# Loading queries by chunk and keys by head, and moving VectorE's inverse and division ahead of its copies

### What is the reference?

```python
h = relu(layernorm(x));  x = x + layer0(h, adj)
h = relu(layernorm(x));  x = x + layer1(h, adj)
# layer 0
q, k, v = heads(h @ Wq + bq), heads(h @ Wk + bk), heads(h @ Wv + bv)
scores = q @ k.T / sqrt(32) + beta * adj
scores = where(adj > 0, scores, -9e15)
out = softmax(scores) @ v
# layer 1
a = q @ k.T * 384 ** -0.5 + adj
a = where(all(a == 0, axis=-1), -inf, a)
out = nan_to_num(softmax(a)) @ v @ Wo.T + bo
```

### Which lines change?

Queries are loaded for all four heads of one chunk at a time (four transfers with rows of 1 KB), once the scores that used the chunk's old ones are made. Keys stay by head, four transfers each. TensorE waits for the queries at the first row of a chunk and for the keys at the first row of a head. On VectorE the inverse moves from row 3 to row 2 of a chunk, and inverse and division both stand ahead of the copies of that pass of the loop. The order of one semaphore's allocation changes, and the attention stage of layer 1 clears the semaphores of that of layer 0 at its start.

```diff
-INVERT_AT = 3
+INVERT_AT = 2
 DIVIDE_AT = 2
...
-        QK_IN = 16 * 8
+        QK_IN = 16 * 4
...
-            def load_qk(r, j):
-                heads = slice(j * HD, (j + 1) * HD)
+            def load_q(r, c):
+
+                columns = slice(c * CHUNK, (c + 1) * CHUNK)
                 for row, part in enumerate((0, 0, 1, 1)):
-                    sp.dma_start(q_st[row * HD:(row + 1) * HD, j].bitcast(F32), scratch.q[r, part, heads, :]).then_inc(qk_loaded[j], 16)
+                    sp.dma_start(q_st[row * HD:(row + 1) * HD, :, columns].bitcast(F32),
+                                 scratch.q[r, part, :, columns].rearrange("(j f) n -> f j n", j=HG)).then_inc(q_loaded[c], 16)
+
+            def load_k(r, j):
+
                 for row, part in enumerate((0, 1, 0, 1)):
-                    sp.dma_start(k_st[row * HD:(row + 1) * HD, j].bitcast(F32), scratch.k[r, part, heads, :]).then_inc(qk_loaded[j], 16)
+                    sp.dma_start(k_st[row * HD:(row + 1) * HD, j].bitcast(F32), scratch.k[r, part, j * HD:(j + 1) * HD, :]).then_inc(k_loaded[j], 16)
...
-            load_qk(0, 0)
+            load_q(0, 0)
+            load_k(0, 0)
             load_adj(0, 0)
...
             for j in range(1, HG):
-                load_qk(0, j)
+                load_k(0, j)
             for q in range(2, NT):
                 load_adj(0, q)
+            for c in range(1, CHUNKS):
+                load_q(0, c)
             load_v(0)
             load_v(1)
             for cc in range(LAST_CHUNK):
                 r, c = cc // CHUNKS, cc % CHUNKS
                 b = r // KD
+
+                if cc and (c == 0 or r + 1 < GROUPS):
+                    sp.wait_ge(scored, cc * CT)
+                    load_q(r if c == 0 else r + 1, (c - 1) % CHUNKS)
                 for j in range(HG):
                     if c == CHUNKS - 1 and r + 1 < GROUPS:
                         sp.wait_ge(scored, r * TILES + c * CT + (j + 1) * QT)
-                        load_qk(r + 1, j)
+                        load_k(r + 1, j)
...
-                if x >= TRAIL:
-                    copy_half(x - TRAIL, 0)
-                    copy_half(x - TRAIL, 1)
+
                 cc = x // CT
                 if x % CT == INVERT_AT and cc:
                     invert(cc - 1)
                 if x % CT == DIVIDE_AT and 2 <= cc < LAST_CHUNK:
                     divide(cc - 2)
+                if x >= TRAIL:
+                    copy_half(x - TRAIL, 0)
+                    copy_half(x - TRAIL, 1)
...
             divide(LAST_CHUNK - 2)
-            invert(LAST_CHUNK - 1)
             divide(LAST_CHUNK - 1)
...
+                if t % CT == 0:
+                    pe.wait_ge(q_loaded[t // CT], QK_IN * (r + 1))
                 if t < CT and t % QT == 0:
-                    pe.wait_ge(qk_loaded[j], QK_IN * (r + 1))
+                    pe.wait_ge(k_loaded[j], QK_IN * (r + 1))
...
-    attend(nc, 0, adj, ident, beta, scratch, spent)
+    spent = attend(nc, 0, adj, ident, beta, scratch, spent)
     project(nc, 1, x, ident, wq1, wk1, wv1, None, None, bv1, scratch)
-    attend(nc, 1, adj, ident, beta, scratch, ())
+    attend(nc, 1, adj, ident, beta, scratch, spent)
```

More of the change, by code:

```diff
@@ L124, in project @@
         consts_in = m.sem("consts_in")
-        x_loaded = m.sem("x_loaded")
         x_free = m.sem("x_free")
@@ L151, in project @@
         v_stored = [m.sem(f"v_stored{i}") for i in range(2)]
+        x_loaded = m.sem("x_loaded")
         N_CONSTS = 4 + (3 if layer == 0 else 1)
@@ L425, in attend @@
         ident_loaded = m.sem("ident_loaded")
-        qk_loaded = [m.sem(f"qk_loaded{j}") for j in range(HG)]
+        q_loaded = [m.sem(f"q_loaded{c}") for c in range(CHUNKS)]
+        k_loaded = [m.sem(f"k_loaded{j}") for j in range(HG)]
         adj_loaded = [m.sem(f"adj_loaded{q}") for q in range(NT)]
@@ L752, in _ @@
                 values(LAST_CHUNK - 1, kt)
+    return m.sems
 def attend_guarded(nc, adj_in, ident_in, scratch):
```

### What does the profiler show before the change?

One profiled execution on the slowest core, in us unless ns is written; L12 is line 12 of the kernel. 1 busy time (PEld: TensorE's weight loads), 2 busy tenths in 40 slices (PEclk: granted clock), 3 DMA queues, 4 the chain that ended last, 5 costly groups with the idle time before them and its releaser, 6 DMA issues. The chain is left out here.

```text
span 3899.9 us, 89071 instructions
## 1 busy us (share of the span) xinstructions
PE 3689.2 (95%) x31752; PEld 2896.6 (74%) x31752; DVE 3175.2 (81%) x5938; ACT 2963.7 (76%) x5392; POOL 713.7 (18%) x291
## 2 busy tenths in 40 slices
PE   7997799999999999999699979999999999999968
PEld 6886577777777777777588867777777777777758
DVE  5665699999989989989566669989989999999955
ACT  3323699999999999999222259999999999999941
POOL 0000671634434251610000000000000000000025
PEclk9998899999999999999799989999999999999989
DMA  5566334434535244442577755344344444352438
GB/s 193 225 238 218 121 107 138 111 117 110 147 85 155 82 145 107 124 111 68 193 284 277 279 172 145 104 127 117 121 141 112 121 110 137 95 154 75 109 118 291
DMA packets 261912, 573.74 MB, mean 147 GB/s; under 512 B 58961, under 2 KB 140785, under 8 KB 261521
## 3 DMA queue, kind: packets, MB, share of 16 engines
q1 hardware_dynamic: 248354, 513.52, 42.3%
q0 software_dynamic: 13168, 55.05, 4.3%
HBM read 391.40 MB, written 176.96 MB: 146 GB/s over the span
## 5 line engine op out<-in xcount | busy, mean ns | idle before, releaser
L635 DVE CUSTOM_DVE_ANT_0 rows_attend<-s_ps_attend,bias_attend 128x1024 f32<-128x1024 f32 x1536 | 1834.1, 1212 | 76.8 <-POOL bias_attend L571 26.3
L595 ACT ACTIVATE rows_attend<-rows_attend,neg_max_attend 128x1024 f32<-128x1024 f32 x1536 | 1781.2, 1160 | 34.2 <-DVE neg_max_attend L635 34.2
L720 PEld LDWEIGHTS t_ps_attend<-ident_attend,rows_attend 128*128 128x128 f32 x12288 | 1409.5, 141 | 334.8 <-issue 98.1
L720 PE MATMUL t_ps_attend<-ident_attend,rows_attend 128*128 128x128 f32 x12288 | 1620.8, 275 | 17.6 <-DVE probs_attend L479 16.4
L479 ACT COPY probs_attend<-t_ps_attend 128x512 f32<-128x512 f32 x1920 | 1117.6, 582 | 189.2 <-PE t_ps_attend L720 174.0
L707 PE MATMUL s_ps_attend<-k_st_attend,q_st_attend 128*128 128x512 f32 x3072 | 1098.9, 439 | 76.3 <-DMA k_st_attend<-k_parts 65.5
L479 DVE COPY probs_attend<-t_ps_attend 128x512 f32<-128x512 f32 x1152 | 792.0, 688 | 243.2 <-PE t_ps_attend L720 243.2
L734 PE MATMUL o_ps_attend<-probs_attend,v_attend 128*32 128x256 f32 x12288 | 743.7, 383 | 1.8 <-DVE out_t_attend L649 1.8
L734 PEld LDWEIGHTS o_ps_attend<-probs_attend,v_attend 128*32 128x32 f32 x12288 | 361.4, 110 | 337.4 <-issue 140.5
L707 PEld LDWEIGHTS s_ps_attend<-k_st_attend,q_st_attend 128*128 128x128 f32 x3072 | 466.4, 192 | 117.6 <-DMA k_st_attend<-k_parts 80.7
L362 PE MATMUL unit_ps_project<-h_t_project,w_parts_project 128*128 128x512 f32 x1728 | 423.8, 400 | 0.0
(11 more groups left out here) (46 smaller groups left out, 1364.7 us busy)
## 6 DMA issues: line engine op xcount, KB each, us to landing
q_st_attend<-q_parts SPq DMA_DIRECT2D x768, 128.0 KB, 2.7
k_st_attend<-k_parts SPq DMA_DIRECT2D x768, 128.0 KB, 3.1
bias_attend<-in_adj SPq DMA_DIRECT2D x128, 512.0 KB, 7.4
q_parts<-parts_project SPq DMA_DIRECT2D x48, 1024.0 KB, 3.9
k_parts<-parts_project SPq DMA_DIRECT2D x48, 1024.0 KB, 3.9
x_project<-in_x POOLq DMA_DIRECT2D x18, 1536.0 KB, 7.5
v_rows<-v_out_project SPq DMA_DIRECT2D x32, 768.0 KB, 4.3
v_attend<-v_rows SPq DMA_DIRECT2D x48, 512.0 KB, 3.4
```

The costliest lines, as they stand in the source:

```text
L595: nc.scalar.activation(rows[:, n % 4], rows[:, n % 4], ACT.Exp, bias=neg_max[:, n // TILES % 2, t:t + 1], scale=-1.0, accum_out=row_sums[: ...
L635: nc.vector.tensor_tensor_reduce(out=rows[:, n % 4], in0=s_ps[:, n % 2], in1=bias[:, b % 2, q], scale=-1.0, scalar=BIG, op0=ALU.add, op1=A ...
L720: last = nc.tensor.transpose(t_ps[:, (2 * n + half) % T_BANKS, k * P:(k + 1) * P], rows[:, n % 4, half * HALF + k * P:half * HALF + (k + 1 ...
```

### How fast was the old version?

| what | value |
|---|---|
| median of 3 runs | 3900.16 us (3894.28 to 3900.51) |
| the profiled execution's own time | 3901.47 us |
| its span | 3899.9 us |
| TensorE (PE) busy | 3689.2 us, 95% |
| VectorE (DVE) busy | 3175.2 us, 81% |
| ScalarE (ACT) busy | 2963.7 us, 76% |
| granted clock, 480 to 1880 us | 1.00 |
| VectorE, one inverse and its transpose | 0.19 and 0.21 us |
| VectorE, one division (L649) | 0.41 us |
| query loads and key loads | 768 each of 128.0 KB |

### What was expected?

TensorE was taken to bound the kernel where the change acts, almost never idle in the attention stages, so only its waits count. Sum: 3900 - 30 - 27 - 6 = 3837 us, range 3805 to 3868.

### What happened to the run time?

Run time went down by 1.7%.

The changed kernel takes 3831.81 us (median of 4 runs, 3830.55 to 3833.92), the kernel before 3898.07 us beside it: a ratio of 0.9831, with a 95% interval of 0.9819 to 0.9843. That is 66 us, faster, as forecast (3837 us). The profiled execution's span is 3830.5 us.

A forecast was written before the change was run, and what follows sets the result against it.

The forecast's parts named there:

- 30 us at the rows before the value products: Score row before a chunk's first value products: inverse and division moved into VectorE's gap save 0.18 us in some 170 chunks.
- 27 us at the changes of group: Score waiting for keys at 46 group borders: four transfers per head, queries loaded earlier, save 0.5 to 0.65 us each.
- 6 us at the starts of the layers: Layer starts: second head's keys issued sooner give back some 6 us; chunk 1's queries may take part back.
- The feared way to the slow side: SyncE's queue: 1 KB query runs delay inverse's round trip and division, value products wait 0.2 us per chunk; 3940 us; slower 0.03.

### Why was the prediction right?

The forecast was 3837 us, made of three gains, 30 us at the rows before the value products, 27 us at the changes of group and 6 us at the starts of the layers; 3831.8 us was measured against 3898.1 us. The main cause of the 66 us is that two waits of TensorE, the engine that is busy almost all of an attention stage, went away. VectorE's inverse of the sums no longer stands ahead of an addition that TensorE waits for (the new order alone: 3856 us), and the keys of a group's fourth head are no longer issued last in a full queue (the new loads alone: 3872 us). The two gains, 41 and 25 us, add up to the whole within intervals of 8 to 9 us.

- **A gap of VectorE is filled, and a late addition comes sooner: right in kind, off in size and in its parts.** The forecast was 0.18 us in 170 chunks, 30 us, by moving inverse and division into an idle gap of VectorE ahead of a copy. The score behind that addition also started the following one 0.03 us late, and nearly every chunk had it: 14.95 us fell to 14.74 us, 37 us in the trace. Expected was that the copy slips by 0.15 us and the addition comes 0.5 us sooner. The copy did not slip, and the addition came 0.32 us sooner, because the addition before it cannot start ahead of its own scores. For the same reason it is the inverse that counts: moved alone it brought chunks to 14.74 us (3867 us in all), the division alone to 14.85 us (3874 us). The step that missed was to count the division's 0.41 us as if all of it delayed that addition: 0.1 us of it did, and none on top of the inverse.
- **Keys wait because they are issued late: right.** 27 us was forecast, 31.7 us came out of the excess in the trace, that is of the time over steady chunks, nearly all of it at the changes of group (35.1 to 3.4 us) and 28 us with the loads changed alone (to 6.7 us). The forecast put 20 us of the 65.5 us waited for keys at the starts of the layers; it was 42.3 us there, in 8 waits, and 23.2 us at the changes of group, in 33. That did not enter its 27 us, which came from the wait at single changes, 0.5 to 0.65 us each. With the fourth head's loads merely put ahead of the divisor's in the old queue, same bytes and transfers, waits for keys fell from 65.5 us in 41 waits to 31.3 us in 5, though the kernel lost 192 us to the divisor that now came late. The forecast did not see that the earlier division helps here too: with VectorE's new order alone the excess fell from 35 to 26 us, while with the inverse alone it stayed at 36 us, as the store that waits for the division stands ahead of keys in the queue.
- **The starts give back 6 us: right in sum.** The second head's keys were to be issued sooner, ahead of most of the other loads. The starts gave back 8.4 us, 8.1 of them in layer 0. In layer 1 a shorter wait for the second head's keys (6.46 to 3.31 us) was eaten by a wait for the queries of chunk 1, now behind the adjacency rows:

```profile
2252.51 2.08 PE L722 MATMUL s_ps_attend<-k_st_attend,q_st_attend 128*128 128x512 f32 x4 [3.31 <-DMA k_st_attend<-k_parts]
...
2267.50 0.80 PE L722 MATMUL s_ps_attend<-k_st_attend,q_st_attend 128*128 128x512 f32 x2 [4.25 <-DMA q_st_attend<-q_parts]
```

- **What was not foreseen: 7.9 us given back outside the attention stages.** From layer 0's last score to layer 1's first it takes 434.1 us where it was 427.7. The matmuls of layer 1's projection take TensorE 363.9 us in it where they took 360.9 us, and the granted clock stands at 0.5 for 3.4 us at 1906 and again at 1954 us, each time after TensorE had been partly idle, which the kernel before does not show. The loads alone had 430.7 us without these two places, the change with keys in halves 433.4 us with them, and the five kernels with the old loads 427.7 to 429.0 us. So the loss stands only in kernels with the new loads; why was not tried and stays open.
- **The feared way to the slow side did not come.** Queries in rows of 1 KB, issued in every chunk, were to hold up the sums' round trip through memory and the division behind it, for 3940 us. Their median landing is 2.9 us where it was 2.7, and with VectorE's new order steady chunks run at 14.74 us with them and with the old loads alike.

A transfer takes SyncE 0.42 us to issue (median of 768), which is little beside the 3.1 us until its keys land, yet 41 issues over 20.8 us, in a chunk of 14.95 us, made the last keys late. The Trainium skill, page "DMA: Bandwidth & Descriptors", section "Issuing engines are not separate DMA queues", says that issuing from several engines "will only save the time on the sequencer it takes to initiate the DMA, which is usually small relative to the DMA itself". Per transfer the trace agrees; over the queue it differs, and here the queue's time decided. The Trainium skill, page "DMA: Bandwidth & Descriptors", section "Rules for kernel authors", advises to coalesce small transfers, as under 64 KB one pays mostly overhead. The runs agree down to that size: cutting the key transfers from 128 to 64 KB cost 22 us (3832 to 3854 us), not by slower landing, which was quicker (2.2 us where it was 2.7), but by the added issues, behind which queries, adjacency rows and divisors came later.

### What carries over to other kernels?

When the limiting engine waits a little on an engine with slack, look for the idle gap of the latter, and ask of each moved operation what its follower waits for next: here only what stood directly ahead of the late instruction was worth its full time. Add up the issue time of a queue over the stretch where it is fullest, not over the kernel. If it exceeds the stretch, reordering may only move the wait to the next user of the queue, as it did here; move whole transfers to another stretch, or make fewer of them.

### What did the runs show of the hardware?

- Reciprocal, transpose and division of 0.20, 0.21 and 0.40 us started within 0.74 us of each other and of the next copy (1185.72 to 1186.46): the profile's durations of these instructions overlap by up to 0.07 us, so that what sums to 0.81 us took 0.74.
- A key transfer of 128 KB landed in 3.1 us (median) before and in 2.7 us in the change, one of 64 KB in 2.2 us. The size matters, and so perhaps does what else is under way: in 15 us of a group's last chunk the transfer engines were busy 0.86 of the time at 213 GB/s before, and 0.57 at 161 GB/s after.
- A divisor put 3.7 us later in one queue made VectorE wait 3.8 us at each of 46 changes of group (175 us), where the kernel before had waited 3.7 us in all. Its list of waits does not tell how little slack was left.
- Waits of some 3 to 5 us of TensorE also cost clock: in that kernel the granted clock stood at 0.5, which is 1.2 GHz, in 37 places of the attention stages, 143 us in all, each beginning within 2 us of the score behind such a wait. In the kernel before, with waits for keys of about 0.6 us at the same changes of group, it did so in one place, for 3.4 us.
